# Turned maxima earlier in each slot, and the last statistics and the root of a norm ahead of a maximum and a row scatter

## What was changed

TensorE's `turn_maxima` moves from the end of an even slot to just behind `scores_turned`. Where the unit whose weighted sums were made in the slot before was the last of a sequence, it first waits until VectorE has read that sequence's output (the same bank). `values` in an even slot waits for the copy of the maxima. VectorE's `copy_maxima` moves from the end of an even slot to just behind `maxima`. In slot 23 the last `measure_one` of layer 0's second norm goes ahead of `maxima`. GpSimd's `inverse_std` for that norm ("b") moves from slot 24, behind the row scatter of slot 23, to slot 23 ahead of that scatter (`dispatch`). One wait is added at `ffn0_second`.

```diff
--- before.py
+++ after.py
@@ -683,13 +683,13 @@
                         inverse_std(i, "c")
                     if f1 and p == 8:
                         inverse_std(i - 1, "d")
-                    if l0 and p == 24:
-                        inverse_std(i + 1, "b")
                     at = unit(i, p - LOW_LAG, l0, l1, f1)
                     if at:
                         low_probabilities(*at)
                     if l1 and p == 0:
                         mask_keys(i)
+                    if l0 and p == 23:
+                        inverse_std(i + 1, "b")
                     if pre and p == 5:
                         inverse_std(i + 2, "a")
                     if f1 and 17 <= p < 17 + 2 * SEQS:
@@ -781,10 +781,13 @@
                                        start=(l == 1 and t == 0 and e == 0), stop=True, skip_group_check=True)
                 mm.then_inc(s_ready[l].by(u), 1)
 
-            def turn_maxima(l, g, u):
+            def turn_maxima(l, g, u, whole):
 
                 k = u // 2
                 pe.wait_ge(max_done[l].sem, max_done[l].at(g, u))
+                if whole:
+                    l_, g_, s_ = whole
+                    pe.wait_ge(o_read[l_].sem, o_read[l_].at(g_, s_))
                 pe.transpose(maxT, negmax[:, k % 2, :], idb[:, :]).then_inc(t_ready[l].by(k), 1)
 
             def scores_turned(l, g, v, two_before):
@@ -808,8 +811,11 @@
                                    start=False, stop=True, skip_group_check=True)
                 mm.then_inc(st_ready[l].by(v), 1)
 
-            def values(l, g, v, seq_before):
+            def values(l, g, v, seq_before, maxima_turned):
                 s, j = divmod(v, 4)
+                if maxima_turned:
+                    l_, g_, u_ = maxima_turned
+                    pe.wait_ge(mt_ready[l_].sem, mt_ready[l_].at(g_, u_ // 2))
                 if v == 0:
                     vn, c = ("v0", 0) if l == 0 else ("v1", 1)
                     pe.wait_ge(lo[vn].sem, lo[vn].at(g, c))
@@ -906,6 +912,8 @@
                           tokT[:, :], start=False, stop=True, skip_group_check=True).then_inc(e_g1.by(n), 1)
 
             def ffn0_second(g, n):
+                if n == 0:
+                    pe.wait_ge(e_act.sem, e_act.at(g, HT0 - 1))
                 pe.wait_ge(e_lo.sem, e_lo.at(g, n))
                 for s in range(SEQS):
                     tok = slice(s * P, (s + 1) * P)
@@ -947,11 +955,18 @@
                 def at(p):
                     return unit(i, p, l0, l1, f1)
 
+                def whole_before(p):
+
+                    done = at(p - AV_LAG)
+                    return (done[0], done[1], done[2] // 4) if done and done[2] % 4 == 3 else None
+
                 for p in range(SLOTS):
                     if at(p):
                         scores(*at(p), at(p - 1))
                     if at(p - ST_LAG):
                         scores_turned(*at(p - ST_LAG), at(p - ST_LAG - 2))
+                    if p % 2 == 0 and at(p - 1):
+                        turn_maxima(*at(p - 1), whole_before(p - 1))
                     if l1:
                         if p in (1, 2):
 
@@ -1032,16 +1047,13 @@
                             push_others(3)
                     if at(p - AV_LAG):
                         l, g, v = at(p - AV_LAG)
+                        turned_here = at(p - 1) if p % 2 == 0 else None
                         if v >= 4:
-                            values(l, g, v, (l, g, v // 4 - 1))
+                            values(l, g, v, (l, g, v // 4 - 1), turned_here)
                         elif l == 0:
-                            values(l, g, v, (1, i - 1, SEQS - 1) if f1 else None)
-                        elif p < AV_LAG:
-                            values(l, g, v, (l, g, v // 4 - 1) if v >= 4 else None)
+                            values(l, g, v, (1, i - 1, SEQS - 1) if f1 else None, turned_here)
                         else:
-                            values(l, g, v, (0, i + 1, SEQS - 1) if l0 else None)
-                    if p % 2 == 0 and at(p - 1):
-                        turn_maxima(*at(p - 1))
+                            values(l, g, v, (0, i + 1, SEQS - 1) if l0 else None, turned_here)
 
             turns(run_turn, pe.Fori)
 
@@ -1529,11 +1541,16 @@
                         divide(0, i + 1, (p - 10) // 4, link_b)
                     if l1 and p in (26, 30):
                         divide(1, i, (p - 26) // 4, link_c)
+                    if l0 and p == 23:
+                        measure_one(0, i + 1, SEQS - 1, link_b)
                     if at(p):
                         maxima(*at(p))
+                    if p % 2 == 0 and at(p - 1):
+                        l, g, u = at(p - 1)
+                        copy_maxima(l, g, u // 2)
                     if f1 and p in (3, 7):
                         measure_one(1, i - 1, 2 + (p - 3) // 4, link_d)
-                    if l0 and p in (11, 15, 19, 23):
+                    if l0 and p in (11, 15, 19):
                         measure_one(0, i + 1, (p - 11) // 4, link_b)
                     if l1 and p in (27, 31):
                         measure_one(1, i, (p - 27) // 4, link_c)
@@ -1616,9 +1633,6 @@
                             turned_low(i + 1, "b", XT, (T, T + 1))
                         if p == 28:
                             top1_rows(i + 1, link_b)
-                    if p % 2 == 0 and at(p - 1):
-                        l, g, u = at(p - 1)
-                        copy_maxima(l, g, u // 2)
 
             turns(run_turn, dve.Fori)
```

## The program it belongs to

```python
x = x + tanh(g_xattn[0]) * L0_xattn(layernorm(x), ctx, ctx, mask0)      # softmax(q k^T / 4 + mask) v, 16 heads
x = x + tanh(g_ffn[0])   * L0_ffn(layernorm(x), Wg, ln_scale, ln_bias, W1, b1, W2, b2)    # top-1 of 8 experts, gelu
x = x + tanh(g_xattn[1]) * L1_xattn(layernorm(x), ctx, mask1, q_w, q_b, k_w, k_b, v_w, v_b)
x = x + tanh(g_ffn[1])   * L1_ffn(layernorm(x), router_w, router_b, sw1, sw3, sw2, ew1, ew2)  # shared swiglu + top-2 of 8
```

## Where the time went without the edit

| what | value |
|---|---|
| time, median of 3 runs | 4636.92 us (4634.05 to 4638.38) |
| the profiled execution: own time, span | 4634.45 us, 4632.7 us |
| TensorE matmul busy | 3528.1 us (76%) |
| VectorE / ScalarE / GpSimd busy | 2893.5 / 2413.2 / 2650.1 us |
| granted TensorE clock, 200 to 3500 us | 0.94 |
| TensorE matmul busy, 200 to 3500 us | 2788.34 of 3300.00 us |

### Profiler output for the unedited kernel

The page is one execution under the profiler, slowest core; times in us unless marked ns, Lnnn a source line. Parts: engine busy times, 40 slices in busy tenths (PEclk is TensorE's granted clock), DMA queues, the critical chain, the costliest instruction groups (busy, mean ns, idle before and its releaser), DMA issues. The chain is left out here.

```text
span 4632.7 us, 116039 instructions
## 1 busy us (share of the span) xinstructions
PE 3528.1 (76%) x40080; PEld 2669.0 (58%) x40081; DVE 2893.5 (62%) x8100; ACT 2413.2 (52%) x4287; POOL 2650.1 (57%) x3097
## 2 busy tenths in 40 slices
PE   1888888888888888888888888888888749999000
PEld 0566666666666666666666666666666537777000
DVE  2666666666666666666666666666666555555333
ACT  1666555656555555555666656555565425555000
POOL 3456555555555555555555555555555555554776
PEclk9999999999999999999999999999999879999555
DMA  4333333333323333333233323333332134444666
GB/s 157 84 89 82 87 88 87 82 82 82 82 82 82 87 88 84 82 82 82 82 82 82 82 82 82 84 86 87 87 83 71 46 119 147 145 148 141 194 201 192
DMA packets 291134, 462.13 MB, mean 100 GB/s; under 512 B 39974, under 2 KB 164668, under 8 KB 289596
## 3 DMA queue, kind: packets, MB, share of 16 engines
q1 hardware_dynamic: 252220, 350.18, 27.1%
q0 software_dynamic: 38400, 104.91, 7.7%
HBM read 257.82 MB, written 178.26 MB: 94 GB/s over the span
## 5 line engine op out<-in xcount | busy, mean ns | idle before, releaser
L640 POOL TENSOR_TENSOR prob<-prob 128x512 f16<-128x512 f32 x1024 | 1199.6, 1182 | 301.2 <-ACT prob L1139 297.6
L1397 DVE TENSOR_REDUCE negmax<-ps 128x4 bf16<-128x512 f32 x1024 | 699.1, 683 | 459.8 <-PE ps L780 444.9
L1137 ACT ACTIVATE prob<-ps,lnP 128x512 f32<-128x512 f32 x1024 | 701.4, 685 | 404.8 <-PE ps L807 403.7
L1139 ACT ACTIVATE prob<-ps,lnP 128x512 f16<-128x512 f32 x1024 | 705.2, 689 | 0.0
L804 PE MATMUL ps<-mT,pick 128*128 128x128 bf16 x4096 | 421.9, 229 | 129.8 <-DVE mT L1402 120.9
L825 PE MATMUL ps<-V_h,prob 128*128 128x17 f16 x8192 | 468.4, 172 | 24.2 <-DVE att L1385 17.8
L825 PEld LDWEIGHTS ps<-V_h,prob 128*128 128x128 f16 x8192 | 423.1, 97 | 87.8 <-issue 46.2
L804 PEld LDWEIGHTS ps<-mT,pick 128*128 128x128 bf16 x4096 | 303.6, 103 | 232.5 <-issue 138.6
L780 PE MATMUL ps<-key_stack,query_stack 128*128 128x128 f16 x4096 | 416.7, 227 | 9.9 <-DMA query_stack<-queries_laid_out 5.2
L807 PE MATMUL ps<-query_stack,key_stack 128*128 128x256 f16 x2048 | 414.4, 286 | 0.0
L825 PE MATMUL ps<-V_l,prob 128*128 128x17 f16 x4096 | 408.9, 171 | 0.0
(11 more groups left out here) (281 smaller groups left out, 9525.1 us busy)
## 6 DMA issues: line engine op xcount, KB each, us to landing
query_stack<-queries_laid_out SPq DMA_DIRECT2D x384, 128.0 KB, 4.0
key_stack<-keys_laid_out SPq DMA_DIRECT2D x192, 256.0 KB, 3.8
ydram<-x_ln SPq DMA_DIRECT2D x136, 256.0 KB, 2.1
x_ln<-in_x SPq DMA_DIRECT2D x32, 512.0 KB, 3.8
ctx_in<-in_ctx SPq DMA_DIRECT2D x32, 512.0 KB, 3.8
queries_laid_out<-Q_h SPq DMA_DIRECT2D x64, 256.0 KB, 2.5
queries_laid_out<-Q_l SPq DMA_DIRECT2D x64, 256.0 KB, 2.7
x_in<-in_x SPq DMA_DIRECT2D x32, 512.0 KB, 5.5
```

Of the source, the lines that this page charges most:

```text
L640: pool.tensor_tensor(PL[:, v % 4, :], P32[:, v % 4, :], PH[:, v % 4, :], ALU.subtract)\
L1137: act.activation(P32[:, v % 4, :], src, ACT.Exp, bias=lnP[:, :], scale=scale)\
L1139: act.activation(PH[:, v % 4, :], src, ACT.Exp, bias=lnP[:, :], scale=scale)\
L1397: dve.tensor_reduce(negmax[:, k % 2, 4 * r:4 * r + 4], ps[:, SQ, :].rearrange("p (c k) -> p c k", c=4), AX, ALU.max, negate=True).then_inc ...
```

## Timing with the edit

Change in run time: -4.5%.

| | before | after |
|---|---|---|
| time, median | 4635.49 us (4632.42 to 4638.38, 4 runs) | 4426.75 us (4422.39 to 4429.37, 4 runs) |
| ratio, 95% interval | | 0.9548 (0.9532 to 0.9563) |
| TensorE matmul busy | 3528.1 us (76%) | 3499.0 us (79%) |
| TensorE busy, 200 to 3500 us | 2788.34 us | 2937.19 us |

The account below looks back on a forecast made before the run. TensorE was taken to bound the kernel in the turns; -184 us (copy waits), -25 us (normalised rows) and +32 us (exposed `values` waits) sum to -177 us, 4460 us, 8 times in 10 within 4375 to 4575 us.

Parts of the forecast that it names:

- 60% of the 306 us: -184 us: TensorE's waits for the copy of the turned maxima, 306 us: 60% gained, the rest given back in other waits; -184 us.
- One share for all places: All TensorE waits for the copy of the turned maxima: one 60% share of the 306 us total, not place by place.
- the way to a slower time: Copy waits behind late maximum and transpose; 512 pairs each holding `values` 0.75 us (384 us) give about 4715 us; slower 0.07.
- The statistics and the root save: -25 us: Waits for normalised rows: 0.68 and 1.01 us saved per turn, at most 54 us over 32 turns; -25 us taken.
- The earlier wait for the output's reading is covered by the scores: TensorE's early transpose of the maxima: its wait until the output is read is hidden by the scores; no cost counted.
- Slots 0 and 30 have no other matmuls: +32 us: `values` waits for the copy; in slots 0 and 30 some 0.5 us are exposed, 2 x 32 x 0.5 = +32 us.

## Looking back

### Why the time came out where it did, and where the reasons were wrong

The time was forecast at 4460 us, 8 times in 10 within 4375 to 4575 us, and came out at 4426.75 us. The direction and the main mechanism were right; two terms and one assurance were not. The two misses partly cancelled, which is luck: the maxima part (the transpose and the copy) was forecast at -184 + 32 = -152 us and gave 217 us, and the 25 us forecast for the norm part did not come.

**The main cause.** The change has two parts: the maxima part (transpose and copy of the maxima early in each even slot) and the norm part (the last statistics and the root of layer 0's second norm early). The copy of the turned maxima stood at the end of VectorE's list of a slot, behind up to 4 us of other work, and TensorE needed it a slot later. With the maxima part alone the kernel took 4422.16 us against 4638.86 us (ratio 0.9533, 0.9517 to 0.9549), which is the full gain. Moving the copy alone is not enough: with the transpose left at the slot's end the kernel took 4648.60 us (ratio 1.0017), and VectorE stood in front of the copy for the transpose, 649 us in all instead of 257 us. The transpose alone was not moved in any run. That it would bring little is argued from the kernel before: in slot 2 of one turn the transpose was there at 2065.35 us and the copy began only at 2069.84 us, behind VectorE's other work. The greatest single place is slot 3 of each turn: it fell from 10.39 to 4.59 us, a wait of 4 us together with matmuls at half clock behind it. Moving the pair of slot 2 alone gave 114 us.

**60% of the 306 us: -184 us.** TensorE waited 306 us in all for the copy, and the forecast took 60% of it as gain, the rest being handed back in waits for exponentials, low halves or a late maximum. Right in kind, too small, and for an incomplete reason. The maxima part gave 217 us, new waits included. What was handed back stood elsewhere: in the full change 91.1 us in front of the transpose, for an output to be read, and 46.2 us for the low half of the context, while waits for low halves of the exponentials (11.4 us) and for maxima (1.9 us) stayed small. Idle time went down by 5.93 us per turn, and the time at half clock (the lower of the two levels of TensorE's granted clock, 1.2 GHz) by 2.14 us, worth up to 1.1 us more. The forecast had no term for the clock, though the profile before had the clock at 0.71 and 0.50 in the 8 us from the start of slot 3's wait. The Trainium skill, "TensorE: Matmul & The Clock Gate", section "Part 1: The HAM clock gate", says that the lower level is the default and that activity of the matmul engine lifts it; these rows agree, with the fall inside the idle stretch and the rise (0.94 from 2074 to 2078 us) behind matmuls.

**One share for all places was a wrong picture.** The sum took one share of the waits of all places, and the way to a slower time spoke of 512 pairs alike. With the pair of slot 2 moved alone the gain was 114 us, with every even slot but slot 2 it was 17 us (ratio 0.9962), and with both 217 us. Idle times nearly added up (3.38 + 1.89 against 5.93 us per turn), the time at half clock did not (0.13 us less, 3.92 us more, 2.14 us less together). With the wait of slot 3 left in, most of the other places' gain was eaten by more matmuls at half clock, 2.27 us more per turn in slot 3 itself and the rest behind other waits; with it gone alone, the 2.67 us wait in slot 21 brought 3.74 us at half clock instead of 0.86 us. Why the lower level lasts longer in one kernel than in another at the same wait is not settled; that it does shows in the means of 27 turns.

**The statistics and the root save: -25 us.** The forecast took the time of the two instructions that no longer stand in front, 0.68 and 1.01 us per turn, as a cut of the waits for normalised rows. This step failed. The norm part alone made the kernel slightly slower, 4649.44 against 4638.86 us (ratio 1.0024, 1.0014 to 1.0034), and adding it to the maxima part changed nothing that was measured (0.9548 against 0.9533, intervals overlapping). The wait that it aims at did fall, from 110.4 to 46.6 us between the maxima part and the full change; the wait for a read output rose from 44.7 to 91.1 us. One turn of the full change shows it (timeline, slots 25 and 26):

```profile
2024.92 2.71 PE L753 MATMUL ps<-id,xn 128*128 128x128 f32 x8 [2.00 <-ACT xn L1165]
...
2028.28 1.28 DVE L1396 TENSOR_SCALAR rden<-rden,nan_row 128x16 f32<-128x16 f32 x1
...
2028.35 1.17 POOL L640 TENSOR_TENSOR prob<-prob 128x512 f16<-128x512 f32 x1
...
2029.60 0.42 DVE L1397 TENSOR_TENSOR att<-ps,rden 128x256 f32<-128x256 f32 x1
...
2030.17 0.26 PE L791 MATMUL ps<-idb,negmax 128*8 128x128 bf16 x1 [0.93 <-DVE att L1397]
```

TensorE leaves the normalised rows earlier, but the division of the next slot now falls together with a GpSimd low half and its small step (the scaling of the 128x16 reciprocals) takes 1.28 us; the transpose waits for the division. In the mean of 27 turns this step takes 1.48 us in slot 26 and 0.23 us in the three other slots that have it; with the maxima part alone it takes 0.23 us in slot 26 too. With the norm part alone it takes 1.51 us there, and TensorE waits for the copy behind it (0.9 us per turn in slot 27, 0.1 us before). How much of the wait in slot 26 is this stretch, and how much is that TensorE comes earlier, was not separated.

**The earlier wait for the output's reading is covered by the scores.** The transpose, now early, first waits until VectorE has read the output in its bank. That this costs nothing was wrong: the wait is 91.1 us in the full change and 44.7 us in the maxima part, against 13.7 us of waiting for such a read, in another place, before. With the seven pairs that have this wait and stand outside slot 2 put back to their old places, the kernel took 4424.07 us (ratio 0.9547), the same as with them moved: the waits for the copy rose by 25 us and those for a read output fell by 24 us.

**Slots 0 and 30 have no other matmuls: +32 us.** Right: the weighted sums now wait for the copy in just these two slots, 0.39 and 0.41 us per turn, 24.5 us between 300 and 3500 us.

**The way to a slower time** supposed that each of 512 pairs holds the weighted sums by 0.75 us. The trace shows this wait 62 times between 300 and 3500 us, at most 0.4 us long.

### What to carry to other kernels

Where one engine makes a small thing that the busiest engine needs a step later, put it first in its engine's list, and move what it waits for on the other engine by as much; here the copy moved alone only turned the wait round. Rank the places by the idle time in one slot with the slower clock behind it, not by the sum over all: here one of sixteen pairs carried half of the gain by itself. Measure places together as well as one by one, since their gains need not add up.

### What the runs showed of the hardware that was not expected

- The matmul engine's lower clock makes waits interact: with about the same 4 us wait in slot 3, the time at half clock in that slot was 4.30 us per turn in the kernel before and 6.57 us with all other copies early. A wait of 2.67 us in slot 21 had 0.86 us at half clock in its slot before, and 3.74 us once the wait of slot 3 was gone.
- VectorE's steps stretch beside GpSimd's low halves: from 0.69 to 1.53 us for a 128x512 step with two SBUF inputs, from 0.42 to 1.37 us for the 128x512 scaling to half precision, from 0.23 to 1.28 us for a 128x16 scaling. Of the 128 steps of the first kind in the kernel before, the 65 with GpSimd idle took 0.69 us in the mean and the 63 beside a GpSimd operation 1.50 us. A tiny operation can thus cost a microsecond on the path to the next transpose.
